# First feed-forward: weights applied to the gate from the fifth expert on, twelve experts and the bias in one PSUM bank, finer waits

**Profile.** The page is one execution under the profiler, slowest core; times in us unless marked ns, Lnnn a source line. Parts: engine busy times, 40 slices in busy tenths (PEclk is TensorE's granted clock), DMA queues, the critical chain, the costliest instruction groups (busy, mean ns, idle before and its releaser), DMA issues.

```text
span 288.2 us, 6305 instructions; the slowest of 8 cores (284.5 to 288.2 us)
## 1 busy us (share of the span) xinstructions
PE 263.5 (91%) x1773; PEld 191.5 (66%) x1773; DVE 214.8 (75%) x555; ACT 202.8 (70%) x478; POOL 149.2 (52%) x123
## 2 busy tenths in 40 slices
PE   7898798999999978879999799999999899799995
PEld 4642474556788754657887586667877687577775
DVE  0627676797878888998879797888556883588785
ACT  2566949999765836877748678879857369576760
POOL 2134036696575544413356159365567339588850
PEclk9999999999999999999999999999999999999999
DMA  6899300000000000000000000022210003601001
GB/s 162 271 331 329 146 2 0 0 5 1 0 2 0 5 0 0 3 0 2 2 2 2 0 2 1 2 76 36 39 36 6 0 2 49 244 0 41 0 0 36
DMA packets 3552, 13.24 MB, mean 46 GB/s; under 512 B 416, under 2 KB 816, under 8 KB 3008
## 3 DMA queue, kind: packets, MB, share of 16 engines
q1 hardware_dynamic: 3520, 12.85, 14.9%
HBM read 12.29 MB, written 0.56 MB: 45 GB/s over the span
## 4 chain that ended last, share of the span: by engine, by line
PE 66%; DVE 14%; issue 7%; ACT 6%; DMA 5%; POOL 1%; DVEq 1%; SPq 0%; ACTq 0%; POOLq 0%
PE ps L563 9%; PE ps L714 8%; PE ps L564 7%; PE ps L565 7%; PE ps L617 4%; PE ps L813 4%; PE ps L827 3%; PE ps L815 3%; PE ps L814 3%; PE ps L764 3%; PE ps L664 3%; PE ps L753 2%; PE ps L646 2%; DMA kp<-r_rows 2%; DVE x_at L1168 2%
## 5 line engine op out<-in xcount | busy, mean ns | idle before, releaser
L1289 POOL TENSOR_TENSOR work<-work 128x512 f32<-128x512 f32 x32 | 40.8, 1277 | 38.8 <-ACT work L931 38.8
L945 ACT ACTIVATE work<-ps 128x512 f32<-128x512 f32 x64 | 38.4, 600 | 15.9 <-PE ps L565 14.5
L1168 DVE SCALAR_TENSOR_TENSOR x_at<-ps,r,x_at 128x128 f32<-128x128 f32 x128 | 35.9, 343 | 6.0 <-PE ps L714 5.1
L714 PEld LDWEIGHTS ps<-w,work 128*128 128x128 f32 x256 | 32.0, 191 | 6.7 <-issue 5.4
L714 PE MATMUL ps<-w,work 128*128 128x128 f32 x256 | 35.2, 280 | 0.6 <-POOL work L1289 0.4
L928 ACT ACTIVATE work<-work 128x512 f32<-128x512 f32 x32 | 20.3, 634 | 20.4 <-DVE work L1155 20.4
L490 POOL TENSOR_TENSOR s_lo<-work,s_hi 128x512 fp32r<-128x512 f32 x16 | 20.7, 1295 | 16.7 <-ACT s_hi L950 11.7
L950 ACT ACTIVATE s_hi<-work 128x512 fp32r<-128x512 f32 x33 | 21.1, 638 | 11.1 <-DVE work L1178 5.1
L1178 DVE SCALAR_TENSOR_TENSOR work<-work,ps 128x512 f32<-128x512 f32 x32 | 21.3, 682 | 7.9 <-ACT work L945 7.8
L1186 DVE SCALAR_TENSOR_TENSOR work<-work,ps 128x512 f32<-128x512 f32 x32 | 21.8, 683 | 6.7 <-ACT work L945 4.0
L1254 POOL TENSOR_TENSOR rs<-vv,minus_half 128x4 f32<-128x4 f32 (+1 forms) x8 | 9.7, 1216 | 31.3 <-DVE vv L1031 29.9
(11 more groups left out here) (203 smaller groups left out, 677.8 us busy)
## 6 DMA issues: line engine op xcount, KB each, us to landing
work<-w SPq DMA_DIRECT2D x1, 2048.0 KB, 17.7
w_sb<-w SPq DMA_DIRECT2D x1, 2048.0 KB, 24.9
kp<-r_rows SPq DMA_DIRECT2D x4, 512.0 KB, 8.2
Cw<-r_rows SPq DMA_DIRECT2D x5, 256.0 KB, 3.9
work<-w10T SPq DMA_DIRECT2D x1, 1024.0 KB, 11.1
w<-w20T SPq DMA_DIRECT2D x1, 1024.0 KB, 19.5
ex<-qk SPq DMA_DIRECT2D x1, 512.0 KB, 4.5
ctx_t<-ctxT SPq DMA_DIRECT2D x2, 256.0 KB, 8.7
```

The lines of the kernel that those rows point to most:

```text
L714: mm = pe.matmul(BANK[b][:, P * s:P * s + P], s0[:, j % 3, P * s:P * s + P], w20[:, j, :], start=True, stop=True, skip_group_check=True)
L945: act.activation(s1t[:, j % 6, :] if t else th1[:, j % 2, :], BANK[b], ACT.Tanh, scale=0.5).then_inc(th1_ready[t], 1)
L1168: ins = dve.scalar_tensor_tensor(out=x_at[t][:, s, :], in0=BANK[yb][:, P * s:P * s + P], scalar=r0[t][:, s, j:j + 1], in1=x_at[t][:, s, :] ...
L1289: pool.tensor_tensor(s0[:, j % 3, :], s0[:, j % 3, :], g0[:, j % 3, :], ALU.mult).then_inc(s0_ready[t], 1)
```

**Starting point.**

| | us |
|---|---|
| median of 3 runs | 289.16 (288.92 to 289.26) |
| the profiled execution, its time | 289.83 |
| its span on the slowest core | 288.2 (other cores from 284.5) |
| TensorE busy | 263.5 (91%) |
| TensorE weight loads, overlapping | 191.5 (66%) |
| VectorE busy | 214.8 (75%) |
| ScalarE busy | 202.8 (70%) |
| GpSimd busy | 149.2 (52%) |

**Computes.**

```python
x = x + L0_xattn(layernorm(x), ctx)          # 8 heads of 64, context of 64 rows per sequence
x = x + L0_ffn(layernorm(x))                 # this stage is what the change is about
x = x + L1_xattn(layernorm(x), ctx, ctx)     # 16 heads of 8
x = x + L1_ffn(layernorm(x))                 # 8 experts, top 2, inner width 512

def L0_ffn(x):                               # 16 experts, top 4, inner width 128
    t = x * rsqrt(mean(x * x) + EPS) * scale
    g = t @ gate_w.T + gate_b
    vals, idx = top_k(g, 4)
    route = sum(one_hot(idx, 16) * softmax(vals)[..., None], axis=-2)
    acc = 0
    for e in range(16):
        h = t @ w1[e].T + b1[e]
        x_glu = minimum(h[..., ::2], 7.0)
        x_lin = clip(h[..., 1::2], 7.0, 7.0)
        s = x_glu * sigmoid(1.702 * x_glu) * (x_lin + 1.0)
        acc = acc + route[..., e:e + 1] * (s @ w2[e].T + b2[e])
    return acc                               # x_lin + 1 is 8: only the even half of w1 matters
```

**Patch.** Experts 4 to 15 (`SCALED = 4`) no longer have an `acc0` of their own. Their gate is formed by one operation of VectorE, (tanh + 1) times the clipped input, and GpSimd multiplies it by the expert's routing weight, which is spread over all partitions; the second ScalarE pass is left out for them. The weights of all experts are transposed early (`rT` follows `route_c`), go to DRAM, and come back by broadcasting DMAs of 256 KB into six slots (`spread0`), which share storage with other tiles of the work buffer. The products `y0` of these twelve experts and the bias product `rb` add up in bank 7, and one operation (`sum0`) adds that bank to `x_at`. `h0` alternates between banks 5 and 6. In products of hi and lo parts the order changes, so that only the last of three waits for the lo part of the moving operand (`mm3`, `y1`). In the second feed-forward of tile 1 the spread of routing weights is issued per expert instead of per two, and the first two `acc1` come later in the order. MERGE is a new string for the new list of steps.

```diff
-BIASED = 3
+SCALED = 4
+SLOTS = 6
...
     steps = [("res0", 0), ("ln_stats", 2)] + late + [("ln_apply", 2), ("T", 2), ("gate", 0), ("route_a", 0),
-                                                     ("route_b", 0), ("route_c", 0)]
+                                                     ("route_b", 0), ("route_c", 0), ("rT", 0)]
...
     for e in range(E0 + 3):
-        if 0 <= e - 3:
+        if 0 <= e - 3 < SCALED:
             steps += [("acc0", e - 3)]
-        if e - 3 == BIASED - 1:
-            steps += [("rT", 0)]
         if e < E0:
             steps += [("h0", e)]
         if 0 <= e - 1 < E0:
             steps += [("s0", e - 1)]
+        if e - 2 == SCALED:
+            steps += [("rb", 0)]
         if 0 <= e - 2 < E0:
             steps += [("y0", e - 2)]
-        if e - 3 == BIASED - 1:
-            steps += [("rb", 0)]
-    return steps
+    return steps + [("sum0", 0)]
...
-        c = j - LATE
-        if t and c >= 0 and c % C1 == C1 - 1 and turned(c, t):
-            steps += [("acc1", c // C1)]
+        for e in range(E1 - 1):
+            if t and j == C1 * e + C1 - 1 + LATE + max(0, 2 - e):
+                steps += [("acc1", e)]
...
+    if name == "h0":
+        return [5 + j % 2]
+    if name == "y0":
+        return [7] if j < SCALED or j == E0 - 1 else []
+    if name == "rT":
+        return [0]
...
+        spread0 = work[:, 6:6 + SLOTS, :]
+        r0_rows = nc.dram_tensor("r0_rows", [TILES, E0 * TILE], F32, kind="Internal").ap()
...
+            def spread_first(e, t):
+
+                sp.dma_start(spread0[:, (e - SCALED) % SLOTS, :],
+                             r0_rows[t:t + 1, TILE * e:TILE * e + TILE].broadcast_to([P, TILE])
+                             ).then_inc(r0_spread[t][(e - SCALED) % SLOTS], 16)
+
             for name, j, t in SCHEDULE:
-                if name == "rT1":
+                if name == "rT":
+
+                    wait_emptied(sp, banks_of(name, j)[0], name, j, t)
+                    sp.dma_start(r0_rows[t:t + 1, :].rearrange("a (e n) -> (a e) n", n=TILE), rT[t]).then_inc(r0_sent[t], 16)
+                    sp.wait_ge(r0_sent[t], 16)
+                    if t == 0:
+                        sp.wait_ge(w11_split, SUBS)
+                    else:
+                        sp.wait_ge(s0_ready[0], E0)
+                    for e in range(SCALED, SCALED + SLOTS):
+                        spread_first(e, t)
+                elif name == "s0" and SCALED <= j < E0 - SLOTS:
+                    sp.wait_ge(s0_ready[t], j + 1)
+                    spread_first(j + SLOTS, t)
...
-                        for i in range(E1 // 2):
-                            sp.dma_start(r_b[1][:, 2 * i:2 * i + 2, :].rearrange("p a n -> p (a n)"),
-                                         r_rows[1:2, 2 * TILE * i:2 * TILE * i + 2 * TILE].broadcast_to([P, 2 * TILE])
-                                         ).then_inc(r_spread[1][i], 16)
+                        for e in range(TURNED[1][1]):
+                            sp.dma_start(r_b[1][:, e, :], r_rows[1:2, TILE * e:TILE * e + TILE].broadcast_to([P, TILE])
+                                         ).then_inc(r_spread[1][e], 16)
...
-            def mm3(dst, l_hi, l_lo, r_hi, r_lo):
-
-                pe.matmul(dst, l_hi, r_lo, start=True, stop=False)
-                pe.matmul(dst, l_lo, r_hi, start=False, stop=False)
-                return pe.matmul(dst, l_hi, r_hi, start=False, stop=True)
+            def mm3(dst, l_hi, l_lo, r_hi, r_lo, rest=None):
+
+                pe.matmul(dst, l_lo, r_hi, start=True, stop=False)
+                pe.matmul(dst, l_hi, r_hi, start=False, stop=False)
+                if rest:
+                    pe.wait_ge(*rest)
+                return pe.matmul(dst, l_hi, r_lo, start=False, stop=True)
...
-                        pe.wait_ge(ctx_split_ready[t], 1)
+                        pe.wait_ge(ctx_hi_done[t], 1)
...
-                    wait_free(pe, b, name, j, t)
+                    wait_free(pe, 7, "y0", E0 - 1, t)
                     if t == 0:
                         pe.wait_ge(loaded["b20"], 16)
                     for s in range(SUBS):
-                        mm = pe.matmul(BANK[b][:, P * s:P * s + P], rT[t][:, P * s:P * s + P], b2r[:, :],
-                                       start=True, stop=True, skip_group_check=True)
-                    mm.then_inc(full[b], 1)
+                        pe.matmul(BANK[7][:, P * s:P * s + P], rT[t][:, P * s:P * s + P], b2r[:, :],
+                                  start=(s == 0), stop=False, skip_group_check=True)
...
-                        pe.wait_ge(split_ready[t], 1)
-                    mm3(BANK[b], w10_hi[:, j, :], w10_lo[:, j, :], in_hi[t][:, :],
-                        in_lo[t][:, :]).then_inc(full[b], 1)
+                        pe.wait_ge(in_hi_done[t], 1)
+                    mm3(BANK[b], w10_hi[:, j, :], w10_lo[:, j, :], in_hi[t][:, :], in_lo[t][:, :],
+                        (split_ready[t], 1) if j == 0 else None).then_inc(full[b], 1)
                 elif name == "y0":
                     pe.wait_ge(s0_ready[t], j + 1)
-                    wait_free(pe, b, name, j, t)
+                    if j < SCALED:
+                        wait_free(pe, b, name, j, t)
                     if t == 0 and j == 0:
                         pe.wait_ge(prep_a, 4)
                     for s in range(SUBS):
-                        mm = pe.matmul(BANK[b][:, P * s:P * s + P], s0[:, j % 3, P * s:P * s + P], w20[:, j, :],
-                                       start=True, stop=True, skip_group_check=True)
-                    mm.then_inc(full[b], 1)
+                        mm = pe.matmul(BANK[7][:, P * s:P * s + P], s0[:, j % 3, P * s:P * s + P], w20[:, j, :],
+                                       start=(j < SCALED), stop=(j < SCALED or j == E0 - 1), skip_group_check=True)
+                    mm.then_inc(y0_done[t] if SCALED <= j < E0 - 1 else full[7], 1)
...
-                        pe.wait_ge(split_ready[t], 2)
+                        pe.wait_ge(in_hi_done[t], 2)
...
-                    wait_lo(pe, j, t)
+                    pe.wait_ge(hi_ready[t], nth(j, t) + 1)
...
                     pe.matmul(BANK[yb], w_hi, hi, start=False, stop=False)
+                    wait_lo(pe, j, t)
...
-                    act.wait_ge(tanh_done[t], j + 1)
-                    act.activation(s0[:, j % 3, :], s0[:, j % 3, :], ACT.Copy, bias=1.0).then_inc(th0_ready[t], 1)
+                    if j < SCALED:
+                        act.wait_ge(tanh_done[t], j + 1)
+                        act.activation(s0[:, j % 3, :], s0[:, j % 3, :], ACT.Copy, bias=1.0).then_inc(th0_ready[t], 1)
...
-                    if j >= 2 and t == 0:
+                    if (j, t) == (0, 0):
+                        act.wait_ge(s0_ready[1], E0)
+                    elif j >= 2 and t == 0:
...
-                elif name == "rb":
-                    wait_full(dve, b, name, j, t)
-                    wait_emptied(dve, banks_of("y0", BIASED - 1)[0], "y0", BIASED - 1, t)
+                elif name == "sum0":
+                    wait_emptied(dve, banks_of("y0", SCALED - 1)[0], "y0", SCALED - 1, t)
+                    wait_full(dve, 7, "y0", E0 - 1, t)
                     flat = x_at[t][:, :, :].rearrange("p s d -> p (s d)")
-                    dve.tensor_tensor(flat, BANK[b], flat, ALU.add).then_inc(free[b], 1)
+                    dve.tensor_tensor(flat, BANK[7], flat, ALU.add).then_inc(free[7], 1)
+                elif name == "s0" and j >= SCALED:
+                    dve.wait_ge(tanh_done[t], j + 1)
+                    dve.scalar_tensor_tensor(out=s0[:, j % 3, :], in0=s0[:, j % 3, :], scalar=1.0, in1=g0[:, j % 3, :],
+                                             op0=ALU.add, op1=ALU.mult).then_inc(gate_ready[t], 1)
...
-                        dve.wait_ge(s0_ready[t], j - 2)
+                        if j - 3 < SCALED:
+                            dve.wait_ge(s0_ready[t], j - 2)
+                        else:
+                            dve.wait_ge(gate_ready[t], j - 2 - SCALED)
...
-                    elif j == BIASED:
-                        wait_emptied(dve, banks_of("rb", 0)[0], "rb", 0, t)
                     else:
...
+                elif name == "s0" and j >= SCALED:
+                    n = j - SCALED
+                    pool.wait_ge(gate_ready[t], n + 1)
+                    pool.wait_ge(r0_spread[t][n % SLOTS], 16 * (n // SLOTS + 1))
+                    pool.tensor_tensor(s0[:, j % 3, :], s0[:, j % 3, :], spread0[:, n % SLOTS, :],
+                                       ALU.mult).then_inc(s0_ready[t], 1)
                 elif name == "s0":
                     pool.wait_ge(th0_ready[t], j + 1)
                     pool.tensor_tensor(s0[:, j % 3, :], s0[:, j % 3, :], g0[:, j % 3, :],
```

(46 more changed lines are left out.)

**Outcome.** Change in run time: +2.3%.

The changed kernel takes 296.06 us (median of 4 runs, 294.99 to 297.57) against 289.17 us before on the same chip: 1.0229 of it, 95% interval 1.0194 to 1.0263. It was forecast to be faster, and it is slower by 6.9 us.

A forecast was written before the change was run, and what follows sets the result against it. It took TensorE to carry the first feed-forward, idling while layer norms, row maxima and expert sums queue on VectorE. Gains of 2.5 + 1.2 + 0.8 + 0.5 = 5.0 us gave 284.2 us, range 279.5 to 289.0.

The forecast's parts named there:

- what can be gained is TensorE's idle time: First feed-forward woven with attention, 90 to 120 us: 2.5 us of TensorE's 5.0 us idle would be gained.
- VectorE's relief: First feed-forward, twelve experts in each tile: weighted sums leave VectorE, gate operations come; 10.5 us net less VectorE work.
- the two closing sums: Each tile's closing sum shrinks from four operations (1.13 us in the chain) to one: 0.6 us gained for each.
- The strongest rival: Gates cross VectorE twice and await routing rows through memory; 24 experts lose 0.1 us each beyond gains: 291.6 us; slower, 0.16.
- The finer waits: Lo parts wanted only by the third product, 0.8 us gained; second routing spread in 256 KB pieces, 0.5 us.

**Why the prediction was wrong.**

It forecast 284.2 us (279.5 to 289.0) with a chance of 0.77 for faster; measured were 296.06 us, 1.0229 of before (1.0194 to 1.0263).

- **The main cause of the outcome is TensorE's granted clock, which the forecast did not have.** Its sum treated idle time of TensorE as something that could only shrink, and left the clock at full without a reason. With the new order two waits for ScalarE became longer, 2.14 us before the query product and 2.05 us before the second gate product of tile 0 (before, the query product waited 1.0 us and the first product behind the same transposes 1.3 us). The clock fell to its lower level behind the gate's wait on six of eight cores and behind the query product's on three, on seven in all. With unread products in these two waits, and nothing else changed, the kernel took 1.0053 of before (1.0015 to 1.0091) in place of 1.0229: 5.1 of the 6.9 us (4.0 us by the longest span of a core). With the gate's wait alone filled it took 1.011 (1.0055 to 1.0164).
- **The step "what can be gained is TensorE's idle time: of the 5.0 us in the two slices I book 2.5" failed.** VectorE was relieved, and TensorE's busy time in these slices (90 to 105 and 105 to 120 us) went from 12.9 and 12.1 us to 12.9 and 11.8 us. At the full clock, with the two waits filled, the first feed-forward of tile 0 with the attention woven into it takes 57.2 to 58.4 us and not 55.2 us, that of tile 1 59.0 and not 58.0 us. The longer chain of an expert took more than VectorE's relief gave: without the spread weights and GpSimd's multiplication by them these parts took 56.6 and 57.5 us. The first of them is still 1.4 us longer than before; no run takes that apart.
- **The 1.2 us booked for the two closing sums did not show.** The four operations of 1.13 us became one of 0.69 us, so 0.4 us each at the most and not 0.6, in parts of the kernel that became longer all the same.
- **The strongest rival had a real mechanism, but not the one that decided.** It gave 291.6 us, since every gate crosses VectorE twice and waits for a routing row from memory, and so loses 2.4 us net of the gains. Where the clock is restored, the kernel takes 290.7 us. That is near, but partly by luck: the chain of the weights cost 2.0 to 3.4 us there, not the 7.4 us that the rival needs against gains of 5.0 us. It could not give 296 us, since it left the clock out too.
- **VectorE's relief was over-sized.** The gate was priced at 0.68 us by an operation that reads PSUM (24 of them are 16.3 and not 16.4 us, which changes nothing). It reads two operands in SBUF, and took 808 ns on average (640 to 1637, median 682); with GpSimd's multiplications for these experts left out, 680 ns. The page of the changed kernel has VectorE at 207.9 us, 6.9 less than before, not 10.5.
- **The finer waits were under-sized.** Booked were 0.8 us for the hi and lo parts and 0.5 us for the smaller spreads, because TensorE "has other work there". Alone they made the kernel before 3.0 us faster: 0.9896 (0.9846 to 0.9947). On the core that was slowest before, TensorE gained 2.0 us of busy time between 225 and 255 us; its longest wait there, 1.8 us, had been for a gate in VectorE's in-order queue behind a sum that waited 3.8 us for the spread. On the other cores that sum waited 0.5 to 2.7 us. So TensorE had no other work there on the core that sets the time. The several finer waits weren't run apart.
- **The new order made the two waits, but the old order is no way out.** With the whole change in the old order the gate's wait was gone and the query product's was 1.4 us, yet the kernel took 1.063 of before (1.0575 to 1.0684), with TensorE held up by the scaled experts and by VectorE's sums elsewhere. No run has a third order.

So of the change's two halves one is a gain of 3.0 us, and the other, the scaled gate, loses about 9.9 us on top of it (296.06 against 286.2 us), about half of it (4.0 to 5.1 us) by the clock.

**What to carry to other kernels.**

When work is taken from an engine that isn't the bottleneck, look for where TensorE will wait afterwards, not only for how much: two waits that grew by about a microsecond cost 5.1 us through the clock, and seventeen products that nobody reads gave that back. Here a relief in busy time was worth nothing, since it was bought with another step in each expert's chain. Look at all cores: the slowest sets the time, and the wait that made it slow (3.8 us for a spread) was 0.5 us on another. Time the halves of a joint change alone: here the small, dull half (which operand is waited for last, smaller transfers) was the gain.

**What the runs showed of the hardware.**

The low clock differs between cores that run the same program. In the changed kernel core 3 waited 2.14 us before the gate product, core 6 as long; core 3 kept 1.000 there, while core 6 ran at 0.66 from 165 to 170 us. Six of the eight cores show the low level there. Nor does the length of a single wait decide: on core 0 of the changed kernel a first low stretch began at 109.2 us, ahead of the query product, with a wait of 1.0 us as the last one before it, while the kernel before had waits of 1.6 and 1.8 us and kept the full clock.

VectorE was slower on SBUF while GpSimd worked there. On core 7 of the changed kernel four layer-norm operations on VectorE took 3.03 us and a gate 1.60 us,

```profile
100.58 1.60 DVE L1137 SCALAR_TENSOR_TENSOR work<-work 128x512 f32<-128x512 f32 x1 [0.28 <-ACT work L962]
102.10 3.03 DVE L1016 TENSOR_SCALAR tz<-x_at,mv,rs 128x128 f32<-128x128 f32 x4
105.06 1.10 DVE L1016 TENSOR_SCALAR z<-x_at,mv,rs 128x128 f32<-128x128 f32 x4
```

while GpSimd did three multiplications in a row:

```profile
100.36 4.18 POOL L1333 TENSOR_TENSOR work<-work 128x512 f32<-128x512 f32 x3
```

As soon as these ended, four such operations took 1.10 us. With the weights left out, and GpSimd's multiplications with them, the first four took 1.11 us at the same place, and the gates 680 ns on average:

```profile
L1131 DVE SCALAR_TENSOR_TENSOR work<-work 128x512 f32<-128x512 f32 x24 | 16.3, 680 | 0.3 <-ACT work L956 0.3
```

The Trainium skill, "SBUF — State Buffer", section "SBUF: two separate sides", says that a VectorE operation with two SBUF inputs and a GpSimd operation that reads SBUF lock the shared port pair for a whole instruction, so that the later one blocks; the trace agrees for the gate, by the 1.60 us beside 0.68 us.
